# Second attention: a GpSimd remainder of 1024 columns as four of 256

**Profile.** How to read it: one execution, slowest core, us unless ns; L and a number is a source line. 1 busy time by engine, 2 the same in 40 slices (tenths; PEclk the granted TensorE clock), 3 DMA queues, 4 the chain that set the end, 5 groups by cost and what they waited for, 6 DMA issues and landing times.

```text
span 2084.9 us, 40790 instructions
## 1 busy us (share of the span) xinstructions
PE 1201.1 (58%) x14200; PEld 840.4 (40%) x14201; DVE 1365.4 (65%) x3132; ACT 907.9 (44%) x1285; POOL 1002.9 (48%) x1051
## 2 busy tenths in 40 slices
PE   2077377775366316576654438777785256767662
PEld 1066255554256302455542114444442114666420
DVE  6666668888556795343555569989897963445452
ACT  3254255664144303233322228888886222333321
POOL 0713224443413336554556426767664166545574
PEclk9999678997589658798976755555555577898875
DMA  4522124430112101343431100000000012444312
GB/s 162 199 62 71 56 71 134 133 113 2 41 55 75 33 19 45 116 159 130 153 108 48 31 11 2 2 2 2 2 2 1 11 44 89 161 151 152 120 47 74
DMA packets 101736, 150.56 MB, mean 72 GB/s; under 512 B 22624, under 2 KB 56032, under 8 KB 100320
## 3 DMA queue, kind: packets, MB, share of 16 engines
q1 hardware_dynamic: 81120, 106.77, 15.5%
q0 software_dynamic: 20480, 41.98, 6.6%
HBM read 74.16 MB, written 74.45 MB: 71 GB/s over the span
## 4 chain that ended last, share of the span: by engine, by line
DVE 21%; POOL 18%; PE 17%; issue 17%; DMA 13%; ACT 5%; another core or an unknown queue 4%; SPq 4%; DVEq 0%; ACTq 0%; POOLq 0%
POOL slots_top L635 10%; POOL AREA L986 7%; DMA slots_top<-XH,ROW 6%; DMA AREA<-results_top,ROW 4%; PE PS L297 3%; PE PS L299 2%; PE PS L298 2%; SPq L1180 2%; PE PS L1624 2%; DVE AREA L957 2%; DVE AREA L405 2%; DVE AREA L1790 2%; ACT AREA L929 2%; PE PS L1640 2%
## 5 line engine op out<-in xcount | busy, mean ns | idle before, releaser
L986 POOL DMA_INDIRECT AREA<-results_top,ROW x320 | 315.3, 985 | 403.3 <-DMA results_top<-AREA 165.6
L635 POOL DMA_INDIRECT slots_top<-XH,ROW x320 | 334.8, 1046 | 355.1 <-DVE ROW L589 182.0
L961 DVE TENSOR_TENSOR AREA<-AREA 128x512 f16<-128x512 f32 (+1 forms) x144 | 125.9, 874 | 122.9 <-ACT AREA L929 94.4
L1585 POOL TENSOR_TENSOR AREA<-AREA 128x1024 f16<-128x1024 f32 x64 | 151.4, 2365 | 91.3 <-ACT AREA L1725 91.1
L929 ACT ACTIVATE AREA<-AREA 128x512 f16<-128x512 f32 (+1 forms) x144 | 111.2, 772 | 162.1 <-DVE AREA L953 69.2
L1814 DVE TENSOR_REDUCE AREA<-PS 128x4 f32<-128x1024 f32 x128 | 156.1, 1219 | 30.3 <-PE PS L1612 29.7
L1718 ACT ACTIVATE AREA<-PS,AREA 128x1024 f32<-128x1024 f32 x128 | 142.7, 1115 | 53.3 <-PE PS L1624 53.2
L1211 POOL TENSOR_TENSOR AREA<-AREA 128x1536 f16<-128x1536 f32 x32 | 99.2, 3099 | 128.5 <-ACT AREA L1390 128.5
L833 PE MATMUL PS<-IDH,AREA 128*128 128x128 f16 x960 | 89.6, 237 | 110.9 <-DMA AREA<-slots_top 93.6
L942 DVE COPY AREA<-PS 128x1024 f16<-128x1024 f16 (+1 forms) x144 | 85.8, 596 | 82.3 <-PE PS L833 34.1
L921 ACT ACTIVATE AREA<-PS 128x512 f32<-128x512 f32 x96 | 57.2, 596 | 188.2 <-remote 104.1
(11 more groups left out here) (290 smaller groups left out, 4742.8 us busy)
## 6 DMA issues: line engine op xcount, KB each, us to landing
AREA<-slots_top SPq DMA_DIRECT2D x96, 256.0 KB
results_top<-AREA SPq DMA_DIRECT2D x96, 256.0 KB
slots_top<-ZERO SPq DMA_DIRECT2D x48, 256.0 KB, 2.5
AREA<-slots_top SPq DMA_DIRECT2D x48, 128.0 KB
results_top<-AREA SPq DMA_DIRECT2D x48, 128.0 KB
AREA<-query_rows SPq DMA_DIRECT2D x96, 64.0 KB, 2.0
slots_top<-XH,ROW POOLq DMA_INDIRECT x320
AREA<-results_top,ROW POOLq DMA_INDIRECT x320
```

The source lines that it names most:

```text
L635: nc.gpsimd.indirect_dma_start(out=L.xs[q], out_offset=bass.IndirectOffsetOnAxis(ap=ROW[:, n:n + 1], axis=0), in_=XH[:, t * 2 * D:(t + 1) ...
L961: nc.vector.tensor_tensor(HH[1][:, v, :HCOL], HF[:, v, :HCOL], HH[0][:, v, :HCOL], ALU.subtract).then_inc(bl_lo.sem, 1)
L986: nc.gpsimd.indirect_dma_start(out=YG[:, g % 2, c * D:(c + 1) * D], out_offset=None, in_=L.ys[g * GT // L.tiles], in_offset=bass.IndirectO ...
L1585: nc.gpsimd.tensor_tensor(PB1[1][:, g, :], PF1[:, g, :], PB1[0][:, g, :], ALU.subtract).then_inc(b_plo[1].sem, 1)
```

**Timings so far.**

| quantity | before |
|---|---|
| median of 3 runs | 2083.69 us (2082.08 to 2083.81) |
| profiled execution, own time | 2086.62 us |
| its span | 2084.9 us |
| GpSimd remainder, L1585, x64 | 151.4 us busy, 2365 ns mean |
| VectorE remainder, L1790, x64 | 98.2 us busy, 1534 ns mean |
| VectorE maximum, L1814, x128 | 156.1 us busy; idle before 30.3 us, of it 29.7 for L1612 on TensorE |
| window 1300 to 1560 us: PE, DVE, ACT, POOL busy | 202.46, 239.14, 217.07, 176.19 us |

**Task.**

```python
        q = (x @ Wq)                                   # then rotated, 16 heads of 8
        k = jnp.repeat((x @ Wk).reshape(B, S, Hkv, hd), G, axis=2)   # rotated too
        v = jnp.repeat((x @ Wv).reshape(B, S, Hkv, hd), G, axis=2)
        ...
        scores = jnp.einsum('bhqd,bhkd->bhqk', q, k) / jnp.sqrt(jnp.float32(D))
        p = jax.nn.softmax(scores, axis=-1)
        o = jnp.einsum('bhqk,bhkd->bhqd', p, v)
        o = o.transpose(0, 2, 1, 3).reshape(B, S, D)
        return o @ Wo
```

**Patch.** Each GpSimd remainder of 1024 columns is formed by four consecutive operations on 256 columns each. They follow the same wait, and the last of them alone signals that the remainder is there. VectorE's remainders stay as they are.

```diff
             def plo(i, c, g):
                 wait(pool, b_phi, 4 * (i * 8 + c) + g + 1)
-                nc.gpsimd.tensor_tensor(PB1[1][:, g, :], PF1[:, g, :], PB1[0][:, g, :],
-                                        ALU.subtract).then_inc(b_plo[1].sem, 1)
+                for k in range(4):
+                    c4 = slice(k * 256, (k + 1) * 256)
+                    ins = nc.gpsimd.tensor_tensor(PB1[1][:, g, c4], PF1[:, g, c4], PB1[0][:, g, c4], ALU.subtract)
+                ins.then_inc(b_plo[1].sem, 1)
```

**After the run.** The kernel now needs 2.0% more time.

With the change the kernel takes 2119.79 us (median of 10 runs) against 2081.04 us for the kernel before (10 runs beside them): 38.75 us more. The ratio is 1.0196, 95% interval 1.0158 to 1.0234; like all ratios here it is formed from the single executions and not from the two medians. The profiled execution after has a span of 2104.0 us. Single executions of one kernel differ by some 20 us: the second attention's first maximum starts at 1233.4 us in the profile before and at 1205.9 us in the one after, though nothing ahead of it was changed.

The account below looks back on a forecast made before the run. A second-attention tile (11.07 us) was taken as bound by the chain of waits through VectorE's maxima and TensorE in program order; 1.3 us x 31 tiles = 40 us more gave 2121 us, range 2092 to 2140.

Parts of the forecast that it names:

- The two remainders do not run together, and take turns by whole instructions.: Second attention: VectorE's remainder, 1.22 us alone, takes 1.89 us beside GpSimd's; GpSimd's shows 2.75 us instead of 2.00 us.
- VectorE gets in at a gap between two GpSimd operations.: Three new gaps in GpSimd's remainder: VectorE's would enter after the second or third piece, finishing up to 0.6 us earlier.
- The pieces add 0.4 us of GpSimd time.: GpSimd's remainder in four pieces: estimated 0.6 us each, 2.4 us for four, against 2.00 us for 1024 columns.
- GpSimd's remainder of group 3 then ends 1.6 us later (1422.0 us instead of 1420.41).: GpSimd's last piece lies behind VectorE's remainder: 1418.4 + 2.4 + 1.22 gives 1422.0 instead of 1420.41.
- TensorE waits 1.3 us a tile, and what stands behind its wait moves with it.: TensorE's fourth-head-group values, wanted at 1420.76, wait until about 1422.1; projection, query transposes and last scores move too.
- VectorE's earlier finish buys nothing.: VectorE finishing its remainder up to 0.6 us earlier gains nothing, as its last maximum's end is set by TensorE.
- The other way that the prediction named: TensorE's wait absorbed, VectorE's 0.6 us saved per tile: 32 x 0.6 = 19 us, giving 2065 us; chance of faster 0.13.
- 1.3 us x 31 tiles = 40 us, slightly less where waits absorb some.: Total loss in the second attention from TensorE's 1.3 us wait in each of 31 tiles: 40 us.

**Why the prediction was right.**

The change made the kernel 38.75 us slower (2081.04 to 2119.79 us, ratio 1.0196) because it let VectorE's second remainder of each tile in between GpSimd's pieces, so that GpSimd's remainder of group 3 ended about 1.5 us later and TensorE waited 1.32 us for it in each tile. The prediction was 2121 us, by this path. By point:

- *The two remainders do not run together, and take turns by whole instructions.* Held. Cut in four, GpSimd's first and third piece showed 1.40 and 1.71 us beside 0.63 us of an undisturbed one, while VectorE's remainders ran. The Trainium skill, page "SBUF — State Buffer", section "Who interferes with whom", says that a VectorE instruction with two SBUF inputs contends with a GpSimd instruction that reads SBUF. The traces agree: VectorE's remainder took 1.22 us alone, and 1.89 us when it came while GpSimd's uncut one ran.

- *VectorE gets in at a gap between two GpSimd operations.* Held, and it is the cause. In the changed kernel VectorE became ready just as the second piece ended, and went ahead of the third. The prediction left open whether it would be the second piece or the third; in its sum for the end of GpSimd's remainder this makes no difference. With group 3's remainder cut in 768 and then 256 columns, VectorE came in before the second piece and the kernel was 1.18% slower (0.55 to 1.81%). With 256 and then 768, the same work with the gap before VectorE was ready, TensorE's wait was gone and the time was that of the uncut kernel (ratio 1.0023, 0.9985 to 1.0061).

- *The pieces add 0.4 us of GpSimd time.* Held: four take 2.42 us in a row, one of 1024 columns 2.00 us. On a remainder with slack this costs nothing that the runs show: with group 1's remainder alone in four pieces the ratio was 0.9991 (0.9950 to 1.0032). That remainder had slack, as the prediction said.

- *GpSimd's remainder of group 3 then ends 1.6 us later (1422.0 us instead of 1420.41).* Held, with one term a little large. It ended 1.50 us later (4.57 us instead of 3.07 us after VectorE's first remainder began). The prediction counted the 1.22 us that VectorE's operation shows; it held GpSimd up for 1.08 us. That the wait still came out as forecast is small luck: TensorE, too, was ready a little sooner, 3.28 us after VectorE's first remainder began (1426.52 - 1.35 - 1421.89) and not 3.36 us as before (1420.70 - 1417.34).

- *TensorE waits 1.3 us a tile, and what stands behind its wait moves with it.* Held. 26.3 us in 20 tiles is 1.32 us, where there was no such wait in that stretch before. VectorE's idle time ahead of its maxima, which wait for TensorE's scores, went from 29.7 to 86.3 us. That TensorE's order carries most of the loss is shown by moving those values behind the projection and the query transposes: with the pieces kept, the attention became 10.6 us longer than in the kernel before instead of 38.6 us, and the kernel 0.85% slower instead of 1.96%.

- *VectorE's earlier finish buys nothing.* Held, as far as the runs go. VectorE's second remainder ended 0.67 us sooner after it was ready (1.22 instead of 1.89 us), and the tile still took 12.42 us instead of 11.06. The trace before shows why little could come of it: the scores that wait for VectorE's next maximum followed the work ahead of them on TensorE after 0.40 us in one tile and 0.48 us in the next, and they follow it after 0.40 us where VectorE is early, so the gain on this path is some 0.08 us in every second tile and not 0.6 us in each. With TensorE's values moved as above, VectorE kept its 1.22 us, no wait for GpSimd was left in the window, and the kernel was still slower than the one before; but there the new order may have a cost of its own, which no run separates. The other way that the prediction named, TensorE's wait absorbed and 0.6 us saved in each tile, for 2065 us, was not taken.

- *1.3 us x 31 tiles = 40 us, slightly less where waits absorb some.* Held. Over the whole stage TensorE's matmuls waited for GpSimd's remainders 32 times, 44.0 us in all, against 3 times and 2.0 us before; the attention became 38.6 us longer from first to last maximum. In the middle of the stage the step from one tile to the next grew by about 1.4 us (12.42 instead of 11.06 us in the tiles shown), a little more than TensorE's wait; what the rest is, the runs do not show.

**What to carry to other kernels.**

Where two engines take turns on something by whole instructions, cutting one engine's operation is not neutral: every cut is a place where the other may enter, and it delays all pieces behind the gap by nearly the whole of its own operation (1.08 of 1.22 us here). Find out first whose result is awaited sooner: here TensorE wanted GpSimd's remainder at once, while nearly all of VectorE's 0.67 us were slack, so the uncut operation was the better order though VectorE looked the busier engine. VectorE's busy share of over 90% (239.14 of 260 us) was no sign that time saved on it would shorten the stage; with 23 second remainders in that window, some 15 us of it (23 x 0.67) were VectorE waiting for its turn.

**What the runs showed of the hardware.**

- The place of one gap decides the order. VectorE's remainder became ready about 1.2 us after GpSimd's really began. (With 768 columns first, the first piece starts at 1401.86 us by the trace, and shows 2.30 us instead of the 1.54 us of one that does not wait; so some 0.76 us pass before it runs, and VectorE's starts at 1403.81.) A gap after 0.6 us left GpSimd its turn to the end, one after 1.54 us let VectorE in, with the same operations in the other order.
- VectorE's remainder shows 1.22 us, but it held GpSimd up for only about 1.08 us: the third piece showed 1.71 us instead of 0.63. The shown time of an operation that waits for its turn includes the wait, on both engines, so a mean such as GpSimd's 854 ns for a piece is not the work in it: an undisturbed piece takes 0.63 us.
